# Graph network layers: aggregate gathers written out on GpSimd, and the one-hots of a layer's last chunk moved

## The diff under test

The aggregate gathers are written out instead of being in a loop; each reads its row numbers from `agg_row` where they are, and the copy into `agg_idx` and its wait are gone. The last round of a layer on VectorE is written out behind the loop, and its second half (the last chunk of the layer) builds no one-hots and moves no hot ids; in the first layer, those for the first chunk of the next are built in `carry_runs`, one ahead of the patch and three behind it. In the second layer they are not built at all. `find_ends` runs ahead of the last round instead of behind it.

```diff
-                def agg_round(i, m):
-                    n = m - NODE_CHUNKS // 2
-                    for half in range(2):
-                        wait_free(n, half)
-                        pool.tensor_copy(agg_idx[:, half, :],
-                                         agg_row[:, bass.ds((2 * i + half) * NODE_CHUNK, NODE_CHUNK)]
-                                         ).then_inc(idx_ready, 1)
-                        pool.wait_ge(idx_ready, 2 * n + half + 1)
-                        pool.nop(nofuse=True)
-                        for k in range(NODE_CHUNK):
-                            pool.indirect_dma_start(
-                                out=agg[:, half, k * D:(k + 1) * D], out_offset=None, in_=maxima[:, :],
-                                in_offset=bass.IndirectOffsetOnAxis(ap=agg_idx[:, half, k:k + 1], axis=0),
-                            ).then_inc(agg_in[half], 16)
...
+                for c in range(NODE_CHUNKS):
+                    half = c % 2
+                    chunks = NODE_CHUNKS * layer + c
+                    if chunks > 1:
+                        pool.wait_ge(updated, chunks - 1)
+                    pool.nop(nofuse=True)
+                    for k in range(NODE_CHUNK):
+                        row = c * NODE_CHUNK + k
+                        pool.indirect_dma_start(
+                            out=agg[:, half, k * D:(k + 1) * D], out_offset=None, in_=maxima[:, :],
+                            in_offset=bass.IndirectOffsetOnAxis(ap=agg_row[:, row:row + 1], axis=0),
+                        ).then_inc(agg_in[half], 16)
...
             def reduce_edges(layer):
-                def edge_round(i, m):
+                def edge_round(i, m, last=False):
                     for half in range(2):
+                        builds = not (last and half == 1)
...
-                        move_hot_ids(1 - half, 2 * m + half + 2)
+                        if builds:
+                            move_hot_ids(1 - half, 2 * m + half + 2)
...
-                            if g in HOT and g != max(HOT):
+                            if builds and g in HOT and g != max(HOT):
                                 build_onehot(list(HOT).index(g), 1 - half, 2 * m + half + 2)
-                        build_onehot(HOTS - 1, 1 - half, 2 * m + half + 2)
+                        if builds:
+                            build_onehot(HOTS - 1, 1 - half, 2 * m + half + 2)
...
-                rounds(dve, layer, edge_round)
+                if layer == 0:
+                    edge_round(0, 0)
+                with dve.Fori(1 - layer, ROUNDS - 1) as i:
+                    edge_round(i, i + ROUNDS * layer)
                 if layer == 0:
                     find_ends()
+                edge_round(ROUNDS - 1, ROUNDS * (layer + 1) - 1, last=True)
...
             def carry_runs(layer):
...
                                              ALU.add, ALU.max).then_inc(carryT_ready, 1)
+                if layer == 0:
+                    move_hot_ids(0, CHUNKS + 1)
+                    build_onehot(0, 0, CHUNKS + 1)
                 dve.wait_ge(carry_ready, layer + 1)
...
                                                ALU.add, ALU.max).then_inc(patched_ready, 1)
+                if layer == 0:
+                    for q in range(1, HOTS):
+                        build_onehot(q, 0, CHUNKS + 1)
```

More of the change, by code:

```diff
@@ L131, in build @@
         agg_row = sb("agg_row", [P, NODE_TILES], i32)
-        agg_idx = sb("agg_idx", [P, 2, NODE_CHUNK], i32)
         agg = sb("agg", [P, 2, NODE_CHUNK * D])
@@ L239, in build @@
         patch_stored = sem("patch_stored")
-        idx_ready = sem("idx_ready")
         agg_in = [sem("agg_in0"), sem("agg_in1")]
```

## The computation

```python
def conv(x, src, dst, edge_attr, W_msg, W_edge, W_root, b):
    msg = x[src] @ W_msg + edge_attr @ W_edge          # 200000 x 96
    agg = segment_max(msg, dst, num_segments=6250)
    agg = where(isneginf(agg), 0.0, agg)
    return agg + x @ W_root + b

h = maximum(layernorm(x), 0.0)
c1 = leaky_relu(conv(h, src, dst, edge_attr_32, W1_msg, W1_edge, W1_root, b1))
c2 = leaky_relu(conv(c1, src, dst, edge_attr_32, W2_msg, W2_edge, W2_root, b2))
return x + c2
```

## The kernel as it stood

| | |
|---|---|
| time, median of 3 | 3645.16 us (3644.94 to 3645.9) |
| profiled execution | 3645.05 us, span 3643.1 us |
| busy | PE 93%, DVE 86%, POOL 75%, ACT 10% |
| mean granted PE clock | 0.967 |
| last edge gather of the first layer on POOL | 1765.58 to 1766.52 us; median 2.4 us from issue to landing |
| first and last aggregate gather of the first layer | start at 1781.52 and 1852.49 us |
| first and last aggregate gather of the second layer | start at 3563.77 and 3633.96 us |
| last chunk of the second layer, VectorE's last add | 3637.86 to 3638.52 us |
| six small operations of `find_ends` | 1775.09 to 1776.45 us |

### One profiled run, no edit

One profiled execution on the slowest core, in us unless ns is written; L12 is line 12 of the kernel. 1 busy time (PEld: TensorE's weight loads), 2 busy tenths in 40 slices (PEclk: granted clock), 3 DMA queues, 4 the chain that ended last, 5 costly groups with the idle time before them and its releaser, 6 DMA issues. The chain is left out here.

```text
span 3643.1 us, 70455 instructions
## 1 busy us (share of the span) xinstructions
PE 3383.0 (93%) x25369; PEld 2667.6 (73%) x25369; DVE 3139.5 (86%) x5385; ACT 355.4 (10%) x778; POOL 2715.0 (75%) x2888
## 2 busy tenths in 40 slices
PE   3999999999999999999589999999999999999980
PEld 3777777777777777777477777777777777777760
DVE  8998888888888888888559888888888888888882
ACT  7100000000000000000110000000000000000000
POOL 7777777777777777777667777777777777777775
PEclk8999999999999999999679999999999999999995
DMA  7333333333333333333223333333333333333333
GB/s 219 98 114 115 112 109 109 109 109 109 109 109 109 109 109 109 109 109 109 87 75 110 109 109 109 109 109 109 109 109 109 109 109 109 110 114 114 111 109 92
DMA packets 181232, 402.68 MB, mean 111 GB/s; under 512 B 70407, under 2 KB 75847, under 8 KB 180951
## 3 DMA queue, kind: packets, MB, share of 16 engines
q1 hardware_dynamic: 88598, 253.26, 18.9%
q0 software_dynamic: 92608, 149.11, 17.6%
HBM read 240.54 MB, written 161.61 MB: 110 GB/s over the span
## 5 line engine op out<-in xcount | busy, mean ns | idle before, releaser
L448 POOL DMA_INDIRECT ring<-y_table,meta_sb x2688 | 2545.9, 947 | 831.3 <-issue 818.5
L985 PE MATMUL psum<-y_parts,search_space 128*128 128x288 bf16 x22400 | 2822.3, 286 | 18.7 <-DVE search_space L736 18.7
L985 PEld LDWEIGHTS psum<-y_parts,search_space 128*128 128x128 bf16 x22400 | 2200.3, 99 | 551.8 <-DVE search_space L736 18.9
L736 DVE TENSOR_TENSOR search_space<-psum,search_space 128x6400 bf16<-128x6400 bf16 x452 | 1574.6, 3484 | 0.0
L824 DVE SCALAR_TENSOR_TENSOR ring<-ring,cut 128x96 f32<-128x96 f32 x3135 | 990.9, 316 | 60.1 <-DVE ring L824 0.2
L799 DVE TENSOR_TENSOR ring<-ring,psum 128x288 f32<-128x288 f32 (+1 forms) x784 | 387.7, 495 | 282.1 <-DMA ring<-y_table,meta_sb 223.1
L972 PE MATMUL psum<-w_edge_sb,ea 128*128 128x288 f32 (+1 forms) x1568 | 526.3, 447 | 49.5 <-DVE ring L799 41.4
L629 ACT COPY y_and_h<-psum 128x288 f32<-128x288 f32 x448 | 178.7, 399 | 3079.1 <-PE psum L985 3073.2
L972 PEld LDWEIGHTS psum<-w_edge_sb,ea 128*128 128x128 f32 x1568 | 262.2, 190 | 178.7 <-DVE ring L799 91.6
L806 DVE TENSOR_REDUCE ring<-y_and_h 128x96 f32<-128x288 f32 x448 | 213.8, 477 | 18.9 <-ACT y_and_h L629 18.6
L981 PEld LDWEIGHTS psum<-w_edge_sb,ea 128*128 128x128 f32 x896 | 170.8, 191 | 47.4
(11 more groups left out here) (83 smaller groups left out, 294.9 us busy)
## 6 DMA issues: line engine op xcount, KB each, us to landing
maxima<-ring SPq DMA_DIRECT2D x112, 960.0 KB, 3.8
ea<-ea_t SPq DMA_DIRECT2D x114, 448.0 KB, 4.2
ring<-y_table,meta_sb POOLq DMA_INDIRECT x2688, 2.4
maxima<-ring SPq DMA_DIRECT2D x112, 384.0 KB, 2.4
hot_sb<-hot_src SPq DMA_DIRECT2D x114, 256.0 KB
y_table<-y_and_h SPq DMA_DIRECT2D x20, 240.0 KB, 2.5
meta_sb<-meta SPq DMA_DIRECT2D x114, 28.5 KB
ring<-x_rows SPq DMA_DIRECT2D x2, 1200.0 KB, 8.8
```

Source lines behind the costliest of these rows:

```text
L448: pool.indirect_dma_start(out=ring_step(slot, j), out_offset=None, in_=y_table[:, :], in_offset=bass.IndirectOffsetOnAxis(ap=meta_sb[:, ha ...
L736: nc.vector.tensor_tensor(wide[:, q, :, :], hot_ids(half).bitcast(bf16)[:, q * P:(q + 1) * P].unsqueeze(1).to_broadcast((P, NODE_TILES, P) ...
L985: last = nc.tensor.matmul(hot_bank(half, q), wide[:, q, k, :], y_parts[:, k, :, :].rearrange("p s d -> p (s d)"), start=False, stop=k == N ...
```

## A guess before measuring

TensorE and GpSimd were taken to pace the edge chunks, GpSimd the aggregate gathers where the change acts. Per layer 0.7 + 1.0 + 6.1 = 7.8 us, 15.6 us in all, gave 3629.5 us, range 3625 to 3635.

## Timing with the edit

Change in run time: -0.35%.

| | before | after |
|---|---|---|
| time, median of 6 runs each | 3645.06 us (3644.13 to 3645.9) | 3632.64 us (3630.57 to 3633.93) |
| ratio | | 0.9965, 95% interval 0.9955 to 0.9975 |
| profiled execution | 3645.05 us, span 3643.1 us | 3633.93 us, span 3632.1 us |
| mean granted PE clock | 0.967 | 0.968 |

The kernel is 12.4 us faster; 15.6 us were forecast. The profiled execution after is one of the longest of the six, so its difference to before is only 11.1 us.

A forecast was written before the change was run, and what follows sets the result against it.

The forecast's parts named there:

- Main cause: Aggregate gathers between the layers and behind the second: GpSimd is the limit; change forecast to give 15.6 us in all.
- the 0.78 us: Wait after each chunk's 0.2 us copy on GpSimd: 15.6 us over 20, to go with the copy.
- The first chunk of a layer: First aggregate chunk, standing behind the patch: gives back the whole 0.98 us of copy and wait per layer.
- The end of a layer: Last message add, held by a one-hot on VectorE: without it stores, patch and everything behind come 0.7 us earlier.
- Nine borders between chunks per layer: Aggregate gathers on GpSimd: without the copy each border gives back 0.68 us, 6.1 us per layer.
- The reserve that the forecast named: VectorE has about a microsecond of slack per pair of chunks, so one layer might give somewhat less.
- The one-hots behind the patch: First layer: three rebuilt one-hots, 10.4 us on VectorE, fit just within the wait for the first aggregates.
- The one ahead of the patch: First layer: one rebuilt one-hot, 3.9 us with the ids, fits on VectorE ahead of the patch.
- The computation of the aggregates' row numbers ahead of the last round: Node ends moved ahead of a layer's last round: costs VectorE 1.4 us, absorbed by waits for gathers.
- The feared code wait: GpSimd waits for code of 100 written-out gathers: 1.1 us before 40 adds 32 us, 3661 us; slower 0.03.

## Looking back

### Why the forecast was right in size and wrong in parts

**Main cause, right.** 15.6 us were forecast, 3629.5 us. The kernel became 12.4 us faster (3645.06 to 3632.64 us) because GpSimd, which paces the stretch in which the aggregates are gathered, no longer stops between chunks of five gathers. A stop was a copy of 0.2 us, on whose result the next gathers waited, and 0.78 us until the first of them started; now it is the ordinary gap of 0.3 us. The gathers written out and without the copy alone give all of the gain (3631.5 us, ratio 0.9961, interval 0.9948 to 0.9975), the moved one-hots alone none (3646.15 us, ratio 1.0002, 0.9993 to 1.0012). Written out but with the copy kept, the kernel takes 3644.27 us: the loop was not the cost.

**What the 0.78 us were, not foreseen.** The forecast put them down to the wait for the copy. With copy and wait kept and only the nop between wait and gather taken out, the gap is 0.27 us and the kernel takes 3633.2 us. So most of the cost was a nop (an instruction that only carries the wait) behind a wait that really blocks, just ahead of an indirect gather: 0.51 us, twenty times. The change made it cheap indirectly: from the second chunk on, its nops stand behind waits that are met before GpSimd comes to them, and there the gap is 0.3 us. The copy by itself costs the smaller part: written out and without any nop, the kernel takes 3633.2 us with the 20 copies and 3629.62 us without them (on two chips, where the kernel before took 3645.43 and 3645.14 us; the second also had the one-hots moved, which gave nothing).

**The first chunk of a layer, wrong.** It was to give the whole 0.98 us of copy and wait. It gave 0.2 us from the patch's scatter (the write of the patched rows) to the first gather in the first layer (3.29 to 3.07 us from start to start) and 0.5 us in the second (3.57 to 3.04): there the changed kernel's nop does stand behind a blocking wait, the one for the scatter's landing. Of the second layer's 0.5 us, 0.3 us are the loop's: its copy started 1.59 us behind the scatter's end, and 1.29 us in the kernel that was written out with the copy kept. Without the nop the first gather starts 2.50 us after the scatter, and the 1.1 us gap behind this gather is 0.3 us; that kernel takes 3629.62 us.

**The end of a layer, wrong.** Taking the one-hot (a matrix that VectorE builds for PE) away from ahead of the last message add was to bring everything behind it 0.7 us earlier per layer, since the rows were taken to land 2.4 us after their gather had ended. But the profile counts its median of 2.4 us from issue to landing, and the last gather takes longer than that: 4.06 us from its start at 1765.39 us to the add at 1769.45 us. SyncE's 960 KB store of the same chunk starts at 1765.03 us, just ahead of it. With that store held back the add comes 2.42 us after the gather's start. Before the change the one-hot was done just as the rows came: the add started 4.09 us after the gather, without a wait. Without the one-hot VectorE waits 3.15 us for them instead, and the patch gather stands where it did (9.54 us behind the last edge gather before, 9.68 after). The Trainium skill, "DMA: Bandwidth & Descriptors", section "Queues, rings and completion order", says that each DMA engine takes turns between the queues that have work for it, a packet at a time. The two landings, 4.06 and 2.42 us, agree with it; no run here shows the turns themselves.

**Nine borders between chunks per layer, right in kind, a little large.** 18 times 0.68 us were forecast, 12.2 us; between the first and the last aggregate gather the traces show 5.6 and 5.4 us, 10.9 in all. The missing 1.3 us are mostly longer gathers: the 98 ahead of each layer's last one take 98.7 us after and 97.6 us before (the group's busy time of 100.6 and 99.8 us, less the two last). A gather mostly takes 0.94 us. Of the changed kernel's 100, 26 take 1.0 to 1.3 us, and each of these overlaps elementwise operations of VectorE (adds, maxima, casts) on data in SBUF; before the change it was 20, with up to 1.5 us. Some of them:

```profile
3579.01 0.95 POOL L482 DMA_INDIRECT agg<-maxima,agg_row  x1 [0.30 <-issue]
3579.91 0.66 DVE L847 TENSOR_TENSOR agg<-agg,root_sb 128x480 f32<-128x480 f32 x1 [5.07 <-DMA agg<-maxima,agg_row]
3580.26 1.12 POOL L482 DMA_INDIRECT agg<-maxima,agg_row  x1 [0.30 <-issue]
3580.61 0.66 DVE L852 SCALAR_TENSOR_TENSOR y_and_h<-agg 128x480 f32<-128x480 f32 x1
3581.50 0.66 DVE L860 TENSOR_TENSOR y_and_h<-y_and_h,rest 128x480 f32<-128x480 f32 x1 [0.23 <-DVE y_and_h L852]
3581.69 1.28 POOL L482 DMA_INDIRECT agg<-maxima,agg_row  x1 [0.30 <-issue]
```

These rows are of the changed kernel's second layer. They show that slow gathers and such operations coincide. Not every overlap slows a gather: the one at 1789.65 us takes 0.94 us although an add runs from 1789.74 us. No run took the operations away, so it is not shown that they are the cause. The Trainium skill, "SBUF — State Buffer", section "SBUF: two separate sides", says that VectorE and GpSimd share a port pair of SBUF under an exclusive lock, which whichever starts first holds for its whole instruction, and that a VectorE operation with two SBUF inputs takes it only against a GpSimd operation that reads SBUF. The gathers read their row numbers from SBUF; the rows above agree with such a lock, and so do the gathers at 0.94 us under the one-hot builds, one of whose inputs is in PSUM, and the one at 1789.65 us, which starts ahead of the add.

The reserve that the forecast named, about a microsecond of slack of VectorE per pair of chunks between the layers, is there: from the second pair on its adds still wait 0.85 to 1.61 us for gathered data once per pair.

**The one-hots behind the patch, right.** They were to fit into VectorE's wait for the first aggregates. Three of them, 10.3 us, do: they end at 1788.16 us, the add starts at 1789.74 us, still released by its data. The one ahead of the patch costs nothing either, as the patch waits for its gather (1.15 us). The computation of the aggregates' row numbers ahead of the last round, on VectorE too, was in the kernel with the moved one-hots alone, and that took no measurably different time.

**The feared code wait, not there.** The strongest way to a slower kernel was that GpSimd would wait for the code of 100 written-out gathers, with a gap of 1.1 us ahead of many of them. The 100 written-out gathers have gaps of 0.3 us as in the loop, and the 1.1 us gap stands only behind the first gather of a layer, as before; this gap goes with the nop and is no matter of code length.

Balance: of the 15.6 us forecast, 1.4 (0.7 per layer end) were never to be had behind the store, about 1.3 stayed at the first chunks (2 times 0.98, less 0.2 and 0.5), and 1.3 went into the aggregate stretch. That is 4 us; the medians miss the forecast by 3.2 us, and the profiled execution, a long one, by 4.5 us.

### What to carry to other kernels

Read what ended the wait on the engine that sets the pace, and then also what stands between the wait and the next instruction: here one nop behind a blocking wait cost about as much as the whole change gained, and with it gone from the written-out gathers the copy could have stayed (3633.2 against 3632.64 us; in the loop, where the wait is on a register's value, that wasn't tried). Before a term is counted for an engine freed ahead of a gathered operand, measure the landing of that very gather, from its start, and look for a large store that begins beside it; a median over thousands of gathers does not tell it. Work taken off an engine that then waits for data gives nothing: VectorE lost 13 us of busy time here, and taking the one-hots away from the layer ends brought nothing.

### What the runs showed of the hardware

- An indirect gather on GpSimd behind a blocking wait starts 0.27 us after the copy that it waits for, with a nop in between 0.78 us. Behind a wait that is already met, a nop costs nothing that the rows show (0.30 us with and without).
- With a nop between, the second gather after the blocking wait for the patch's scatter starts 1.1 us after the first has ended instead of 0.3 us; at the later chunks' waits for the copy it does not.
- The rows of a layer's last edge gather (128 rows) were added 2.42 and 2.52 us after its start with the store held back, and 4.06 and 4.01 us after it when a 960 KB store began 0.4 and 0.3 us ahead of it.
- The last chunk's 1344 KB stored together instead of 960 KB ahead of 384 KB put the patch gather 0.9 to 1.0 us further behind the last edge gather (one run, both layers).
